# Layer 2 of a two-layer graph kernel: probabilities transposed by DMA transposes, their product two row tiles behind the scores

### What does this kernel compute?

```python
def _L0_gnn_ref(cur, incidence_m):
    mask = incidence_m > 0
    head = mask.astype(incidence_m.dtype)
    head = head / jnp.maximum(jnp.sqrt(jnp.sum(head * head, axis=-1, keepdims=True)), EPS)
    inc = incidence_m + head
    return (inc @ cur) / jnp.sum(inc, axis=-1, keepdims=True)

def _L1_gnn_ref(x, spatial_encoding, edge_encoding, Wq, bq, Wk, bk, Wv, bv):
    q = x @ Wq.T + bq
    k = x @ Wk.T + bk
    v = x @ Wv.T + bv
    scale = 1.0 / jnp.sqrt(jnp.asarray(q.shape[-1], q.dtype))
    a = q @ k.T * scale + spatial_encoding + edge_encoding
    return jax.nn.softmax(a, axis=-1) @ v

x = _layernorm(x + _L0_gnn_ref(x, adj), axis=-1)
x = _layernorm(x + _L1_gnn_ref(x, adj, adj, Wq, bq, Wk, bk, Wv, bv), axis=-1)
```

### What does the change do?

The transposes of `prob` on TensorE and their evictions go. ScalarE casts `prob` as a whole to f16 (`p_hi`), VectorE subtracts it for the rest (`p_lo`), and SyncE issues one DMA transpose of each into `t_hi` and `t_lo`, 128 x 2048 f16 each. The product of tile t - 2 now follows the scores of tile t, and the residual of tile t - 3 stands in VectorE's step t. Layer 1 is unchanged.

```diff
+        p_hi = [sb(f"p_hi{i}", [P, N], F16) for i in range(2)]
+        p_lo = [sb(f"p_lo{i}", [P, N], F16) for i in range(2)]
...
+        def turned_count(t, b):
+
+            return (t + 2 - b) * 8
...
+            def turn_prob(t, b):
+
+                sp.wait_ge(prod_done, t + (NT - 1))
+                sp.wait_ge(p_hi_done, t + 1)
+                sp.dma_start_transpose(t_hi[b][:, :, :], p_hi[b][:, :]).then_inc(pt_hi_loaded[b], 16)
+                sp.wait_ge(p_lo_done, t + 1)
+                sp.dma_start_transpose(t_lo[b][:, :, :], p_lo[b][:, :]).then_inc(pt_lo_loaded[b], 16)
+
             for b in range(2):
                 load_adj2(b, b, first=True)
-            load_adj2(2, 0)
-            load_adj2(3, 1)
-            with sp.Fori(2, NT - 3, 2) as t:
-                for b in range(2):
-                    load_adj2(t + b + 2, b)
-                    store_out(t + b - 2, b)
-            for t in range(NT - 4, NT):
+            for t in range(2):
+                load_adj2(t + 2, t)
+                turn_prob(t, t)
+            for t in range(2, NT - 2):
+                load_adj2(t + 2, t % 2)
+                turn_prob(t, t % 2)
+                store_out(t - 2, t % 2)
+            for t in range(NT - 2, NT):
+                turn_prob(t, t % 2)
+                store_out(t - 2, t % 2)
+            for t in range(NT - 2, NT):
                 store_out(t, t % 2)
...
-            def prob_transposes(t, c, reuse=True):
-
-                if c == 0:
-                    pe.wait_ge(exp_done, t + 1)
-                if reuse:
-                    pe.wait_ge(lo_done, (t + NT) * NG + (c - 1))
-                transpose_group(prob, c, ps_t[c % 2])
-
-            def prob_product(t, b, g):
-                if g == 0:
-                    pe.wait_ge(z_done, t + (NT - 1))
-                pe.wait_ge(lo_done, (t + NT) * NG + g + 1)
-                product_group(b, g, v_split)
+            def prob_product(t, b):
+                pe.wait_ge(z_done, t + (NT - 1))
+                pe.wait_ge(pt_hi_loaded[b], turned_count(t, b))
+                pe.wait_ge(pt_lo_loaded[b], turned_count(t, b))
+                for g in range(NG):
+                    product_group(b, g, v_split)
 
             def layer2_step(t, b):
 
 
                 for c in range(NG):
                     qk_chunk(t, b, c)
-                    prob_transposes(t - 1, c)
-                for g in range(NG):
-                    prob_product(t - 1, 1 - b, g)
+                prob_product(t - 2, b)
...
-            def layer2_step(t, b, pv=True, y=True):
+            def layer2_step(t, b, first=False, y=True):
 
                 if y:
                     act.wait_ge(qk_done, t * NG)
                     y_hi_tile(t + 1, 1 - b)
-                if pv:
-                    for g in range(NG):
-                        hi_group((t + (NT - 1)) * NG + g, 1 - b, g, ps_t[g % 2])
+                if not first:
                     act.wait_ge(den_r_done, t)
+                    act.wait_ge(p_lo_done, t)
                 act.wait_ge(bias_done, t + 1)
                 nc.scalar.activation(prob, score, ACT.Exp, scale=2.0, bias=exp_bias[:, :],
                                      accum_out=den[:, :]).then_inc(exp_done, 1)
+                act.wait_ge(exp_done, t + 1)
+                if not isinstance(t, int) or t >= 2:
+                    act.wait_ge(pt_hi_loaded[b], turned_count(t - 2, b))
+                nc.scalar.copy(p_hi[b][:, :], prob).then_inc(p_hi_done, 1)
...
-            def layer2_step(t, b, z=True, pv=True, y=True, reuse=True):
-
-                if z:
-                    attend(t - 2, b)
+            def prob_lo(t, b):
+
+                dve.wait_ge(p_hi_done, t + 1)
+                if not isinstance(t, int) or t >= 2:
+                    dve.wait_ge(pt_lo_loaded[b], turned_count(t - 2, b))
+                nc.vector.tensor_tensor(p_lo[b][:, :], prob, p_hi[b][:, :], ALU.subtract).then_inc(p_lo_done, 1)
+
+            def layer2_step(t, b, z=True, y=True, reuse=True):
+
                 if y:
                     y_lo_tile(t + 1, 1 - b)
+                if z:
+                    attend(t - 3, 1 - b)
+                row_sum(t - 1)
+                prob_lo(t - 1, 1 - b)
                 for c in range(NG):
                     score_chunk(t, b, c)
-                    if c == 0 and pv:
-                        row_sum(t - 1)
-                    if pv:
-                        lo_group((t + (NT - 1)) * NG + c, 1 - b, c, ps_t[c % 2])
                     if z and c == 1:
-                        out_tile(t - 2, b, reuse)
+                        out_tile(t - 3, 1 - b, reuse)
                 softmax_bias(t)
...
             row_sum(NT - 1)
-            for g in range(NG):
-                lo_group((2 * NT - 1) * NG + g, 1, g, ps_s[g])
-                if g == 1:
-                    attend(NT - 2, 0)
-            out_tile(NT - 2, 0)
-            attend(NT - 1, 1)
-            out_tile(NT - 1, 1)
+            prob_lo(NT - 1, 1)
+            for t in range(NT - 3, NT):
+                attend(t, t % 2)
+                out_tile(t, t % 2)
```

More of the change, by code:

```diff
@@ L178, in gnn_layers @@
         den_r_done = sem("den_r_done")
+        p_hi_done = sem("p_hi_done")
+        p_lo_done = sem("p_lo_done")
+        pt_hi_loaded = [sem(f"pt_hi_loaded{i}") for i in range(2)]
+        pt_lo_loaded = [sem(f"pt_lo_loaded{i}") for i in range(2)]
         out_ready = sem("out_ready")
@@ L519, in _ @@
             v_y_product(NT - 1)
-            qk_chunk(1, 1, 0)
-            qk_chunk(1, 1, 1)
+            for c in range(NG):
+                qk_chunk(1, 1, c)
             pe.wait_ge(y_kept, NT * KD)
             pe.wait_ge(v_lo_done, NT)
[L525 to L528, removed]
-            for g in range(NG):
-                prob_product(0, 0, g)
-            with pe.Fori(2, NT - 3, 2) as t:
+            with pe.Fori(2, NT - 1, 2) as t:
                 for b in range(2):
                     layer2_step(t + b, b)
[L534 to L538, removed]
-            for g in range(NG):
[L540 to L546, removed]
+            for b in range(2):
+                prob_product(NT - 2 + b, b)
         @block.scalar
@@ L687, in _ @@
             act.wait_ge(y_kept, NT * KD)
-            layer2_step(0, 0, pv=False, y=False)
-            with act.Fori(1, NT - 2, 2) as t:
+            layer2_step(0, 0, first=True, y=False)
+            layer2_step(1, 1)
+            with act.Fori(2, NT - 3, 2) as t:
                 for b in range(2):
-                    layer2_step(t + b, 1 - b)
+                    layer2_step(t + b, b)
+            layer2_step(NT - 2, 0)
             layer2_step(NT - 1, 1, y=False)
-            for g in range(NG):
-                hi_group((2 * NT - 1) * NG + g, 1, g, ps_s[g])
         @block.vector
@@ L959, in _ @@
             layer2_step(1, 1, z=False)
-            layer2_step(2, 0, reuse=False)
+            layer2_step(2, 0, z=False)
             layer2_step(3, 1, reuse=False)
-            with dve.Fori(4, NT - 3, 2) as t:
+            layer2_step(4, 0, reuse=False)
+            with dve.Fori(5, NT - 2, 2) as t:
                 for b in range(2):
-                    layer2_step(t + b, b)
-            layer2_step(NT - 2, 0)
+                    layer2_step(t + b, 1 - b)
             layer2_step(NT - 1, 1, y=False)
             row_sum(NT - 1)
-            for g in range(NG):
-                lo_group((2 * NT - 1) * NG + g, 1, g, ps_s[g])
-                if g == 1:
-                    attend(NT - 2, 0)
-            out_tile(NT - 2, 0)
-            attend(NT - 1, 1)
-            out_tile(NT - 1, 1)
+            prob_lo(NT - 1, 1)
+            for t in range(NT - 3, NT):
+                attend(t, t % 2)
+                out_tile(t, t % 2)
 def kernel(x, adj, L1_gnn_Wq, L1_gnn_bq, L1_gnn_Wk, L1_gnn_bk, L1_gnn_Wv, L1_gnn_bv):
```

### What does the profiler show before the change?

How to read it: one execution, slowest core, us unless ns; L and a number is a source line. 1 busy time by engine, 2 the same in 40 slices (tenths; PEclk the granted TensorE clock), 3 DMA queues, 4 the chain that set the end, 5 groups by cost and what they waited for, 6 DMA issues and landing times.

```text
span 361.2 us, 7984 instructions
## 1 busy us (share of the span) xinstructions
PE 341.7 (95%) x2780; PEld 272.8 (76%) x2780; DVE 250.6 (69%) x608; ACT 189.1 (52%) x306; POOL 60.2 (17%) x94
## 2 busy tenths in 40 slices
PE   0969998999999999999999999999999999999994
PEld 0858887998999999975876777677767776776683
DVE  3798898888887789555567557755765576558543
ACT  1647898888888884344442334343334433343350
POOL 1582333222222221120000000000000000000001
PEclk9999999999999999999999999999999999999998
DMA  7943354333333333003321331234123402340000
GB/s 232 383 186 117 125 178 166 118 118 116 116 116 116 116 116 118 0 0 118 117 70 65 131 131 47 84 131 131 32 99 131 131 15 116 131 131 15 13 6 29
DMA packets 10577, 38.89 MB, mean 108 GB/s; under 512 B 1216, under 2 KB 6208, under 8 KB 6720
## 3 DMA queue, kind: packets, MB, share of 16 engines
q1 hardware_dynamic: 10560, 38.67, 30.7%
HBM read 36.57 MB, written 2.10 MB: 107 GB/s over the span
## 4 chain that ended last, share of the span: by engine, by line
issue 56%; PE 32%; DVE 5%; ACT 2%; DMA 2%; POOL 1%; SPq 1%; POOLq 0%; DVEq 0%; ACTq 0%
PE ps_o L373 19%; PE ps_s L366 7%; PE ps_t L400 2%; PE ps_t L407 2%; DVE inc L797 2%; DMA bk_s<-in_bk 2%; DVE inc L707 2%; ACT mask L561 1%; PE ps_t L343 1%; PE ps_t L385 1%; POOL rstd L288 1%; DVE t_lo L717 1%; ACT t_hi L567 1%; DVE mask L786 1%; ACT sign L555 1%
## 5 line engine op out<-in xcount | busy, mean ns | idle before, releaser
L373 PE MATMUL ps_o<-v_split,t_hi 128*128 128x256 f16 x512 | 84.7, 273 | 0.0
L373 PE MATMUL ps_o<-x_split,t_hi 128*128 128x256 f16 x480 | 81.7, 273 | 0.2
L567 ACT CAST t_hi<-ps_t 128x512 f16<-128x512 f32 x60 | 35.1, 586 | 87.7 <-PE ps_t L366 87.7
L373 PE MATMUL ps_o<-v_split,t_lo 128*128 128x256 f16 x256 | 69.8, 273 | 0.0
L373 PE MATMUL ps_o<-x_split,t_lo 128*128 128x256 f16 x240 | 65.4, 273 | 0.0
L717 DVE TENSOR_TENSOR t_lo<-ps_s,t_hi 128x512 f16<-128x512 f32 x68 | 45.9, 685 | 19.6 <-ACT t_hi L567 19.5
L288 POOL TENSOR_TENSOR rstd<-var_eps,minus_half 128x1 f32<-128x1 f32 x32 | 20.7, 647 | 222.4 <-DVE var_eps L732 222.4
L373 PEld LDWEIGHTS ps_o<-v_split,t_hi 128*128 128x128 f16 x512 | 50.1, 98 | 5.6
L373 PEld LDWEIGHTS ps_o<-x_split,t_hi 128*128 128x128 f16 x480 | 46.3, 98 | 6.1 <-DVE t_lo L717 0.8
L483 PE MATMUL ps_s<-xt_hi,yt_hi 128*128 128x512 f16 x128 | 48.5, 379 | 0.0
L483 PE MATMUL ps_s<-xt_lo,yt_hi 128*128 128x512 f16 x128 | 48.5, 379 | 0.0
(11 more groups left out here) (90 smaller groups left out, 455.9 us busy)
## 6 DMA issues: line engine op xcount, KB each, us to landing
adj_s<-in_adj SPq DMA_DIRECT2D x30, 1024.0 KB, 5.1
adj_s<-in_adj SPq DMA_DIRECT2D x4, 512.0 KB, 6.7
xs<-in_x SPq DMA_DIRECT2D x4, 512.0 KB, 8.1
out<-out_t SPq DMA_DIRECT2D x16, 128.0 KB, 4.9
wq_s<-in_wq SPq DMA_DIRECT2D x1, 256.0 KB, 5.5
wk_s<-in_wk SPq DMA_DIRECT2D x1, 256.0 KB, 5.5
wv_s<-in_wv_t SPq DMA_DIRECT2D x1, 256.0 KB, 9.5
bv_s<-in_bv SPq DMA_DIRECT2D x1, 128.0 KB, 9.6
```

Source lines behind the costliest of these rows:

```text
L373: last = nc.tensor.matmul(ps_o[b][:, 0:D], left[:, j, :], right[:, j, c:c + D], start=(j == 0 and a == 0), stop=(j == NT - 1 and a == 2))
L567: nc.scalar.copy(t_hi[b][:, g * LANES:(g + 1) * LANES, :], bank[:, :]).then_inc(hi_done, 1)
```

### How fast was the old version?

| | before |
|---|---|
| time, median of 3 runs | 362.68 us (362.58 to 363.18) |
| span of the profiled execution | 361.2 us |
| PE busy | 341.7 us (95%) |
| DVE busy | 250.6 us (69%) |
| ACT busy | 189.1 us (52%) |
| DMA, mean rate over the span | 108 GB/s |
| granted TensorE clock in 240 to 340 us | 1.00 |
| PE / DVE / ACT busy in 240 to 340 us | 100.0 / 63.9 / 38.2 us |

### What was predicted before the run?

The prediction took SyncE's DMA queue as the limit, at about 12.4 us per tile against 12.17 before: 3 us more over the tiles and 11 us more in the tail gave 376 us, range 350 to 405.

### Did it help?

The edit cost 1.6% of the run time.

The changed kernel took 369.08 us (median of 4 runs, 367.67 to 371.46) against 362.93 us for the kernel before (4 runs, 362.58 to 364.11). The ratio is 1.016, with a 95% interval from 1.0115 to 1.0204: slower by about 6 us.

A forecast was written before the change was run, and what follows sets the result against it.

The forecast's parts named there:

- the DMA queue: SyncE's queue in layer 2: transpose pair, load and store need about 12.4 us per tile, costing 3 us over the tiles.
- in the tail 11 us more: After the last exponential: cast, subtraction, both transposes, product and rest take about 25 us against 13.4 before.
- the price of the transposes: Layer 2, SyncE's queue: a guess of 6 us per 512 KB transpose, mostly one after the other.
- The ring of 11.1 us: Layer 2, ScalarE and VectorE, bias to bias: about 11.1 us per tile; alone it saves some 16 us over 15 tiles.
- The rival case of the prediction: Layer 2: transposes near plain-load rate hide, the ring sets the pace, 16 us saved, 7 lost: 353.5 us; faster had chance 0.37.
- TensorE's new need of 10.4 us per tile: Layer 2: without four transpose groups, 1.75 us, TensorE needs 10.4 us per tile instead of 12.17, but will not get there.

### Why was the prediction wrong?

13 us slower were forecast (376 us), 6.15 us were measured (362.93 to 369.08). The direction came true, but the DMA queue, which was to cost time over the tiles, cost none. Over the tiles 3 us more were forecast and 1.5 us less measured; in the tail 11 us more were forecast and 7.7 measured. The range of 350 to 405 us held the time; it was wide because the transpose had no price.

**The main cause.** Taking 1.75 us per tile off TensorE bought nothing, because a ring of ScalarE and VectorE became just as long as TensorE's old step: 12.27 us per tile against 12.17 before. The tail then cost 7.7 us, and with 1.5 us less between the first and the last exponential that is the measured +6.2. The number that shows the ring: moving one 0.43 us subtraction (`yt_lo`, the low part of the next tile's left operand) from the head of VectorE's step to its end, with every DMA transpose left in place, brought the step to 10.48 us and the kernel to 345.4 us, 0.948 of the kernel before (0.941 to 0.955).

**The step that failed: the price of the transposes. Each was put at 6 us, more than a whole load, one after the other, so that the DMA queue would become the limit at 12.4 us per tile.** A transpose of 128 x 2048 f16 (512 KB) is issued in 1.6 us and lands 3.7 us after its issue, and the two of a tile start some 4.5 us apart, when their inputs are ready. SyncE's issues of a step, the pair, the load and the store, take about 4 of its 12.3 us, and no engine waited for a transpose in the full steps. With VectorE's order mended the same transfers kept up with a step of 10.48 us. The pace of 12.27 us that came close to the forecast 12.4 had another cause; that the two agree is luck. The Trainium skill, page "Advanced Engine Details and Errata", section "X-Bar Transpose (TRN2)", says that "TRN2 transpose DMAs are as fast as regular DMAs"; this trace bears it out only in part. A transpose of 512 KB takes 3.7 us to land and a plain load of 1024 KB 4.9: half the bytes in three quarters of the time. In DMA engine time they were dearer still: before, 98 GB/s kept the DMA engines busy for a share of 0.29, and the transposes' 85 GB/s on top raised it to 0.68, an estimate of 1.5 times as much engine time per byte.

**The ring of 11.1 us: the right ring, with members missing.** A second limit was forecast, shorter than the queue's: a ring of the exponential, the cast `p_hi`, the subtraction `p_lo`, the scores and the bias (the terms given add up to 11.0). Those members alone take 9.82 us, as the last step shows, which has no `yt` to make. What was left out is the order within each engine: `yt_lo` stood first in VectorE's step and waited for `yt_hi`, that operand's high part, which ScalarE casts only after `p_hi`; the residual of tile t - 3 was queued behind `yt_lo`. Work that was ready and could have run in VectorE's 4.6 us of waiting therefore ran after it, for about 2.3 us in every full step. The rival case of the prediction, 353.5 us with the pair hidden and this ring as the pace, had the same gap: the pair did hide and the kernel took 369.1 us.

**The tail: 11 us more forecast, 7.7 measured, from two errors that partly cancel.** The forecast's terms add up to 25.3 us from the last exponential's end, which is 11.9 more than the 13.4 of before; 21.1 were measured. From the end of the last exponential to the last product, 15 us were forecast (2.1 for the cast, 12 for the pair, 1 more) and 8.1 measured (1.9 for the cast, 2.3 for the subtraction and 3.8 for the second transpose to land; the first one ran beside the subtraction). The product was counted at 5.2 us and took 8.2, because TensorE had been idle for 4.36 us and then ran at the lower clock (0.50). With the two waits of the tail filled with matmuls whose result nobody reads, both products ran at full clock and the tail fell from 23.2 to 20.5 us. With the last tile alone transposed on TensorE and the remaining wait filled, the kernel took 363.7 us, 1.0016 of the kernel before (0.9982 to 1.0050).

**TensorE's new need of 10.4 us per tile** was right: it is the pace, 10.48 us, once VectorE's order is mended, with TensorE busy for all of 125.8 us over 12 steps.

### What carries over to other kernels?

When work leaves the bounding engine, write down the next ring engine by engine in program order, with every operation that stands between its members, and ask of each one what it waits for: an operation of 0.4 us at the head of an in-order queue can hold back all that is ready behind it. Put what waits for another engine last, and what is ready into the gap. A transfer that hides in the middle of a pipeline stands open at its end, where the last tile may be worth the old way; but that pays only as long as the bounding engine has nothing left to do there, so mend the pace first and look at the tail again.

### What did the runs show of the hardware?

- The DMA transposes were cheap for the queue: 1.6 us of issue and 3.7 us to landing for 512 KB from SBUF to SBUF (5.2 us at the longest), with a 1024 KB load between one pair and the next. The busy share of the DMA engines in layer 2 rose from 0.25 (240 to 340 us) to between 0.54 and 0.70 in slices of 20 us from 220 to 340 us, and nothing waited for it there; at the step of 10.48 us it was 0.78, and still nothing did.
- An idle stretch of TensorE can cost more than its own length: after the 4.36 us in the tail the product ran at the lower clock and took 2.7 us more than with the wait filled. After 2.5 us of waiting the next product ran at clock 0.50 in two kernels (the last tile on TensorE; the filler in the last wait alone) and at 1.00 in the profiled execution of the changed kernel, where the fall came after the next wait, of 4.36 us. After 1.84 us, in the kernel with VectorE's order mended, there was no fall. Which wait is followed by the fall was not settled; with both filled there was none.
- In layer 1, which is the same in all these kernels, the granted clock between 20 and 35 us fell in some profiled executions and not in others. In the two where it was 0.50 from 25 to 30 us the first exponential started at 169.0 us, in those at 1.00 in that stretch at 166.0 to 167.0. That is more than some of the differences looked for here, so stretches were compared from the first exponential on.
